# Two tables in place of three for the scatter-adds of a graph network's first edge stage

## The diff under test

The number of tables goes from three to two. A scatter-add k then writes table k mod 2 and waits for scatter-add k-2, in place of table k mod 3 and scatter-add k-3. Two tables are allotted, zeroed, loaded and added up.

```diff
 TR = NPAD + P
-KT = 3
+KT = 2
 ZB = 24
```

## What the kernel has to compute

```python
src_bi = jnp.concatenate([src, tgt], 0)
tgt_bi = jnp.concatenate([tgt, src], 0)
mi = jnp.concatenate([x[src_bi], x[tgt_bi], ef_bi], 1)
h = relu(_layernorm(mi @ msg_w1 + msg_b1, g1, b1)) @ msg_w2 + msg_b2
agg = jax.ops.segment_sum(h, tgt_bi, num_segments=3125)
...
x = _layernorm(x + x + update(x, agg))
```

## Where the time went without the edit

| | |
|---|---|
| median of 3 runs | 5497.12 us (5492.95 to 5500.54) |
| the profiled execution | 5479.62 us, span 5477.9 us |
| first scatter-add, last scatter-add start at | 146.6 us, 2465.1 us |
| busy from 800 to 1500 us: PE, DVE, ACT, GpSimd | 655.0, 658.6, 528.3, 568.4 us |
| instructions of GpSimd from 800 to 1500 us | 433 |
| GpSimd idle before its first scatter-add | 18.20 us |
| GpSimd waited for a scatter-add's landing, in all | 1.7 us, 5 times |
| ACT waited for one before it refilled `X2`, 170 to 2400 us | 174.7 us, 55 times |

### One profiled run, no edit

The page is one execution under the profiler, slowest core; times in us unless marked ns, Lnnn a source line. Parts: engine busy times, 40 slices in busy tenths (PEclk is TensorE's granted clock), DMA queues, the critical chain, the costliest instruction groups (busy, mean ns, idle before and its releaser), DMA issues.

```text
span 5477.9 us, 94722 instructions
## 1 busy us (share of the span) xinstructions
PE 4674.3 (85%) x27130; PEld 3396.8 (62%) x27130; DVE 4600.0 (84%) x13379; ACT 3623.4 (66%) x12258; POOL 4061.2 (74%) x3715
## 2 busy tenths in 40 slices
PE   3899999999999999985988888488888886999994
PEld 2887777777777777764555555355555554545543
DVE  4999999999999999986989888588888877777775
ACT  3777777777777777762777777367676764555552
POOL 4788888888888888884777777577777764777775
PEclk6889999999998999998999999699999998999997
DMA  8767777777666666653777776466776653555553
GB/s 235 155 159 176 185 174 177 183 174 183 158 158 155 163 155 156 158 104 100 203 200 201 197 200 190 134 207 215 211 212 208 212 173 96 155 160 157 161 157 94
DMA packets 652763, 938.46 MB, mean 171 GB/s; under 512 B 105208, under 2 KB 362354, under 8 KB 651970
## 3 DMA queue, kind: packets, MB, share of 16 engines
q1 hardware_dynamic: 432546, 583.92, 34.4%
q0 software_dynamic: 219680, 348.31, 30.5%
HBM read 616.90 MB, written 318.36 MB: 171 GB/s over the span
## 4 chain that ended last, share of the span: by engine, by line
POOL 49%; issue 21%; PE 14%; DVE 8%; DMA 6%; ACT 2%; SPq 1%; POOLq 0%; DVEq 0%; ACTq 0%
POOL arena L1749 25%; POOL tab L1382 12%; POOL arena L1400 11%; DMA tab<-arena 3%; DMA arena<-T,srcI 3%; PE PS L2274 2%; PE PS L1936 2%; PE PS L2252 1%; PE PS L1711 1%; POOL arena L1431 1%; PE PS L792 1%; PE PS L2264 1%; PE PS L996 1%; PE PS L2265 1%; PE PS L998 1%
## 5 line engine op out<-in xcount | busy, mean ns | idle before, releaser
L1749 POOL DMA_INDIRECT arena<-T,srcI x2112 | 2017.2, 955 | 806.2 <-issue 626.9
L1382 POOL DMA_INDIRECT tab<-arena x680 | 1112.8, 1636 | 226.4 <-issue 204.4
L1400 POOL DMA_INDIRECT arena<-T,srcI x784 | 806.2, 1028 | 286.8 <-issue 280.7
L1736 DVE TENSOR_TENSOR_SCAN arena<-arena,PS 128x512 f32<-128x512 bf16 x588 | 749.3, 1274 | 161.1 <-PE PS L2585 80.9
L1720 ACT ACTIVATE arena<-PS 128x512 f32<-128x512 f32 x588 | 348.3, 592 | 624.0 <-PE PS L1711 624.0
L1816 DVE TENSOR_SCALAR arena<-PS,nodeid 128x512 bf16<-128x512 f32 x908 | 628.0, 740 | 75.6 <-PE PS L1797 75.6
L996 PE MATMUL PS<-We,arena 65*128 65x256 f32 x1568 | 496.1, 399 | 73.2 <-DVE arena L1056 52.9
L2567 PE MATMUL PS<-arena 128*128 128x512 bf16 x2400 | 555.5, 382 | 0.0
L1936 PE MATMUL PS<-arena 128*128 128x396 bf16 x2800 | 538.0, 349 | 8.2 <-DVE arena L1816 7.3
L792 PE MATMUL PS<-arena 128*128 128x448 bf16 x2184 | 521.5, 397 | 0.8 <-DVE arena L805 0.8
L998 PE MATMUL PS<-arena 128*128 128x256 f32 x1568 | 486.4, 392 | 0.0
(11 more groups left out here) (321 smaller groups left out, 10954.2 us busy)
## 6 DMA issues: line engine op xcount, KB each, us to landing
H<-arena SPq DMA_DIRECT2D x784, 256.0 KB, 2.5
arena<-keepR SPq DMA_DIRECT2D x294, 256.0 KB, 4.7
arena<-wF SPq DMA_DIRECT2D x98, 512.0 KB, 5.4
arena<-T,srcI POOLq DMA_INDIRECT x2896, 3.2
arena<-in_ea64T SPq DMA_DIRECT2D x98, 256.0 KB
arena<-sH SPq DMA_DIRECT2D x98, 256.0 KB
arena<-dH SPq DMA_DIRECT2D x98, 256.0 KB
arena<-S SPq DMA_DIRECT2D x98, 256.0 KB
```

What stands on the lines that cost most here:

```text
L1382: e.indirect_dma_start(out=tabs[k % KT], out_offset=at_rows(iA[b % 10][:, c:c + 1]), in_=X2[n % 3][:, c, :], in_offset=None, compute_op=AL ...
L1400: e.indirect_dma_start(out=Gs[b % NR][:, c, :], out_offset=None, in_=T0, in_offset=at_rows(srcI[:, CB * b + c:CB * b + c + 1])).then_inc(g ...
L1736: ins = e.tensor_tensor_scan(s[b % n][:, h, :], kR[g % 6][:, h0:h0 + CB * P], src[h], s[(b - 1) % n][:, h, CB * P - 1:CB * P] if b else in ...
L1749: e.indirect_dma_start(out=dst[:, c, :], out_offset=None, in_=T_tab, in_offset=at_rows(srcI[:, CB * b + c:CB * b + c + 1])).then_inc(gs.of ...
```

## Expected

The prediction took GpSimd to bound the first edge stage. Its terms, -11 + 13 + 1 = +3 us, gave 5500 us, a difference within noise, in a range of 5480 to 5545 us.

## On the chip

The kernel needs nearly the same time, 0.47% more.

With two tables the kernel took 5520.74 us (median of 8 runs, 5508.4 to 5525.9), before it 5493.5 us (8 runs, 5490.66 to 5500.54). The ratio is 1.0047, interval 1.0036 to 1.0058: slower by about 27 us.

A forecast was written before the change was run, and what follows sets the result against it.

The forecast's parts named there:

- a rival with many late landings: First edge stage: a twelfth of landings 1.5 us late adds 80 us less slack, say 5545 us; slower by over 0.2%: 0.36.
- the terms of the sum: First edge stage: -11 us for one zeroing less, +13 for late landings, +1 for the last 36 scatter-adds; +3 us.
- GpSimd bounds the stage: First edge stage, 51 to 2468 us: GpSimd's scatter-add and gather pair repeats every 3.2 us without a hole.
- One zeroing less gives 11 us at the start: Sync queue before the first batches' loads: one of three table zeroings removed starts the pipeline about 11 us earlier.
- The third table's load and sum in the node stage give nothing: Node stage: they end before the gathers that the stage waits for, so dropping them gives no gain.
- Late landings in the steady pattern cost 13 us: First edge stage, 640 scatter-adds: perhaps one in six lands beyond 6.1 us, mostly by 0.2 us; 10 to 20 us.
- The last 36 scatter-adds cost 0 to 3 us: End of first edge stage: scatter-adds 1.85 us apart, 3.4 us of 3.7 used, costing 0 to 3 us more.

## Afterwards

### Why the forecast of no clear difference missed, though its range held

The main cause: GpSimd sets the pace of the first edge stage, and with two tables, where each scatter-add waits for the second last, it stood 33 us for landings that three tables had hidden; 10 us of that the earlier start gave back. With all three tables zeroed and loaded as before but each scatter-add behind the second last, the kernel took 5524.8 us (ratio 1.0063, 1.0047 to 1.0078) and GpSimd waited 47.8 us in all, as with two tables (47.2), against 1.7 before. The prediction was 5500 us in a range of 5480 to 5545; measured were 5520.74 us. The range held by its width: its upper end came from a rival with many late landings, while the terms of the sum made +3 us where their measured values make +23.

**GpSimd bounds the stage: right.** In the steady pattern a scatter-add and a gather follow each other every 3.2 us without a hole. Idle time before the scatter-adds, less the first one's, grew from 208.2 to 244.6 us (226.4 - 18.2; 253.6 - 9.0), and the stage from first to last scatter-add by 42.5 us. Of that 36.4 are this idle time, 10.2 longer scatter-add instructions (1112.8 to 1123.0 us), less 4.1 in the gathers. The longer instructions are only in part due to the change: with three tables, the long wait and one zeroing moved they took 1118.2 us.

**One zeroing less gives 11 us at the start: right.** The first scatter-add came 10.0 us earlier (146.62 to 136.59 us). With three tables and the short wait it came at 145.4 us, so the lead belongs to the zeroing. Moving the third zeroing one iteration back, with three tables and the long wait, brought the first scatter-add only 3.2 us forward and the time to 5488.1 us (ratio 0.9991, 0.9982 to 1.0), as another load then stood 9.2 us behind the zeroing. Whether three tables could have the same lead with the zeroing placed better isn't shown, as only this one place was tried.

**The third table's load and sum in the node stage give nothing: right.** The first gather of the node stage came 32.5 us later, like the last scatter-add, and the first gather of the next edge stage 36.8 later (2560.0 to 2596.8). No gain shows there.

**Late landings in the steady pattern cost 13 us: the step that failed, as it was too low.** Two parts:
- The ordinary late ones cost 14.8 us above the nominal gap, close to the 13. But the shape was wrong: 33 waits, one scatter-add in twenty and not one in six, by 0.45 us on average and up to 1.9, so that the two errors nearly cancel, which is luck. The rival that would have made 5545 us had a twelfth of the landings late by 1.5 us; landings past 6.1 us were about that frequent (6.6% before, 8.5% after), but cost much less.
- One landing of 18.49 us, outside the 13 us altogether. A single store of 3,200 node counts as single floats, issued at 201.72 us, held up the scatter-add begun at 201.16. Three tables left almost no wait from it: before, the landing took 15.41 us, but the iteration behind it had gathers alone, and the next scatter-add on that table waited 1.35 us. That pause helped: a third last scatter-add starts 9.6 us ahead in the steady pattern, so by estimate some 6 us of the 15.4 would have shown without it. With two tables GpSimd stood 12.48 us. With that store in 128 pieces of 100 bytes and still two tables, the wait fell to 0.44 us, the waits above the nominal gap by 10.0 us in all and the time to 5512.96 us (ratio 1.0034, 1.0022 to 1.0046). The trace of before had this landing in its chain of waits, as the longest by far; the prediction passed over it.

**The last 36 scatter-adds cost 0 to 3 us: too low.** With no gathers between them they were 1.87 us apart before (65.41 us over 35) and 2.11 after (73.95 over 35), 8.5 us in all, 6.1 of it counted as waits. Starts 1.85 us apart leave 3.7 us from one to the second next, less the 0.3 that lie between landing and start: 3.4 us. The one landing of 3.40 us that the forecast took as typical used all of it; others took 3.8 to 4.5 us, and where no slack is left every longer one costs.

Sum by what was measured: -10.0 + 14.8 + 12.2 + 6.1 = +23 us; the medians have +27. The profiles have +32.5 at the last scatter-add, but the profiled execution before was a quick one, 11 us under the fastest of its eight timed runs; against the run with one zeroing moved, the stage is 32 us longer in place of 42.5, which with the 10 us of the start makes +22. The 4 us between +23 and +27 stay open.

That landings get slower because only two tables share the work didn't hold: three tables with the short wait had the same waits and the same stage length, 2359.5 us against 2360.9.

Why the wait can't just be dropped: the Trainium skill, page "DMA: Bandwidth & Descriptors", section "Two DMAs through the same engine are not ordered", says that a later transfer's completion doesn't mean that an earlier one has finished writing, so that the completion semaphore is the only order that a kernel has. No run here shows that, as in every kernel a scatter-add started only when the one before it on its table had landed (with three tables and the short wait, because the scatter-add just ahead had waited for it).

### What to carry to other kernels

When a rotation of buffers or tables gets one shorter, compare its slack with the spread of completions, not with their middle, and look for the single longest completion in the trace. If the issuing engine sets the pace, what lies beyond the slack is paid nearly in full: with three tables and the short wait, 34.6 us of waits above the nominal gap made the kernel 31 us slower. A chain of waits is a poor sample of completions, as it shows those that something waited for. Check which part of the gain comes from having less to prepare; it can be kept apart from the rotation, and here it was a third of what the waits cost. A transfer of thousands of single elements beside a serial chain of transfers is worth a look of its own.

### What the runs showed of the hardware

The busy time of an indirect transfer is not its duration. A scatter-add shows 1.54 us of POOL in the quiet end of the stage and lands 3.40 us after its start. The Trainium skill, page "Perfetto Trace Analysis", section "DMA Instruction — SWDGE (GPSIMD)", says that the profiler's end of such an instruction is the end of descriptor generation, not of the data movement. The trace agrees in that the record ends 1.86 us before the landing; what GpSimd does in its 1.54 us no run here shows.

Landing has a floor and a long tail. With each scatter-add behind the one before it, the 680 landings took 3.2 us at least, 3.6 in the median and 16.3 at most. In the last 36, with no gathers between them, the median was 3.4 and the longest 4.4 us; with gathers between them they took 3.3 to 6.1 us from 1000 to 1038 us. Beside the store of 3,200 single floats, landings took 15.4 us before, 18.5 with two tables and 16.3 with one. Only that store was tested; which other work makes the rest of the tail isn't shown. Such a wait is costed by the stretch rather than by one figure.

The same transfer can hold the sync queue for very different times. Of three zeroings in a row the first took 0.59 us of the queue, the next two 10.99 and 11.52. One issued alone behind smaller loads took 0.59 us again, and the load behind it stood 9.22.
